# First layer's input kept as (token parity, feature) x 125 instead of feature x 250

**Profiler page.** How to read it: one execution, slowest core, us unless ns; L and a number is a source line. 1 busy time by engine, 2 the same in 40 slices (tenths; PEclk the granted TensorE clock), 3 DMA queues, 4 the chain that set the end, 5 groups by cost and what they waited for, 6 DMA issues and landing times.

```text
span 1424.7 us, 42213 instructions
## 1 busy us (share of the span) xinstructions
PE 1369.3 (96%) x14349; PEld 954.5 (67%) x14349; DVE 1069.9 (75%) x2394; ACT 976.1 (69%) x1796; POOL 760.0 (53%) x1796
## 2 busy tenths in 40 slices
PE   4999999999999999999999999999999999999996
PEld 2457667677677766767767676776776776677664
DVE  3677877877777787887787787788778778778742
ACT  1467676777777777777777777777777777777662
POOL 2455555555555555555555555555555555555331
PEclk9899999999999999999999999999999999999996
DMA  2222222222212212222221221221222222122100
GB/s 64 63 63 64 47 57 64 52 48 64 60 43 61 64 45 57 64 49 51 64 58 43 63 63 46 57 64 46 54 64 55 46 63 63 44 60 58 33 7 6
DMA packets 108042, 76.07 MB, mean 53 GB/s; under 512 B 56389, under 2 KB 107846, under 8 KB 108010
## 3 DMA queue, kind: packets, MB, share of 16 engines
q1 hardware_dynamic: 108010, 75.65, 22.7%
HBM read 51.52 MB, written 24.06 MB: 53 GB/s over the span
## 4 chain that ended last, share of the span: by engine, by line
PE 91%; issue 3%; DMA 2%; SPq 1%; DVE 1%; ACT 1%; POOL 1%; POOLq 0%; DVEq 0%; ACTq 0%
PE o_bank L415 17%; PE exp_bank L399 12%; PE m L641 9%; PE max_bank L384 8%; PE m L454 5%; PE m L587 4%; PE m L519 4%; PE m L424 4%; PE m L566 4%; PE m L509 4%; PE m L426 3%; PE m L554 3%; PE m L464 2%; PE m L494 2%; PE m L634 2%
## 5 line engine op out<-in xcount | busy, mean ns | idle before, releaser
L819 DVE TENSOR_REDUCE neg_max<-max_bank 125x4 f32<-125x1000 f32 x512 | 612.0, 1195 | 53.9 <-PE max_bank L384 43.1
L666 ACT ACTIVATE probs<-exp_bank 125x1000 f32<-125x1000 f32 x512 | 513.0, 1002 | 143.0 <-PE exp_bank L399 142.7
L415 PE MATMUL o_bank<-probs,v_aug 125*32 125x250 f32 x4096 | 273.4, 380 | 0.0
L399 PE MATMUL exp_bank<-q_stack,k_stack 51*125 51x250 bf16 (+1 forms) x2048 | 219.4, 293 | 6.4 <-issue 4.1
L384 PE MATMUL max_bank<-k_stack,q_stack 48*125 48x250 bf16 x2048 | 198.3, 271 | 5.9 <-DMA k_stack<-k_parts 4.2
L1011 POOL TENSOR_TENSOR st<-st,minus_half 125x2 f32<-125x2 f32 (+1 forms) x192 | 175.6, 915 | 15.1
L399 PEld LDWEIGHTS exp_bank<-q_stack,k_stack 51*125 51x125 bf16 (+1 forms) x2048 | 97.6, 131 | 102.5 <-issue 78.5
L415 PEld LDWEIGHTS o_bank<-probs,v_aug 125*32 125x32 f32 x4096 | 118.8, 110 | 66.3 <-issue 32.5
L1043 POOL TENSOR_TENSOR z_parts<-z_rest,z_parts 128x500 bf16<-128x500 f32 x64 | 68.4, 1068 | 168.8 <-DVE z_parts L853 168.8
L1025 POOL TENSOR_TENSOR sh_parts<-neg_max,one 125x16 bf16<-125x16 f32 x128 | 27.6, 216 | 227.7 <-DVE neg_max L819 225.7
L641 PE MATMUL m<-x_rows,w_sb 128*128 128x250 f32 x512 | 145.7, 408 | 1.5 <-ACT x_rows L730 0.8
(11 more groups left out here) (113 smaller groups left out, 2455.1 us busy)
## 6 DMA issues: line engine op xcount, KB each, us to landing
x_in<-x SPq DMA_DIRECT2D x64, 187.5 KB
k_parts<-z_parts SPq DMA_DIRECT2D x128, 93.8 KB, 3.0
k_stack<-k_parts SPq DMA_DIRECT2D x128, 93.8 KB
k_stack<-k_parts SPq DMA_DIRECT2D x128, 62.5 KB
q_parts<-z_parts SPq DMA_DIRECT2D x64, 93.8 KB, 2.4
q_stack<-q_parts SPq DMA_DIRECT2D x128, 46.9 KB
q_stack<-shift_parts SPq DMA_DIRECT2D x256, 5.9 KB
q_stack<-q_parts SPq DMA_DIRECT2D x128, 31.2 KB
```

What stands on the lines that cost most here:

```text
L399: last = pe.matmul(exp_bank[0:P, m, kt * NT:(kt + 1) * NT], k_stack[k][at:at + rows, side, pair, kt * P:(kt + 1) * P], q_stack[k][at:at + ...
L415: last = pe.matmul(o_bank[32 * j:32 * j + 32, side * NT:(side + 1) * NT], v_aug[k][:, side * R + kt, head, :], probs[:, head, kt, :], star ...
L666: act.activation(probs[:, head:head + 2].rearrange("p h k q -> p h (k q)"), exp_bank[0:P, :, 0:R * NT], ACT.Exp, scale=SCALE).then_inc(exp ...
L819: dve.tensor_reduce(neg_max[:, side].rearrange("p r (m g) -> p m r g", g=PAIRS)[:, :, :, pair], max_bank[0:P, :, 0:R * NT].rearrange("p m ...
```

**Old kernel.**

| what | before |
|---|---|
| time, median of 3 (lowest to highest) | 1428.93 us (1428.75 to 1432.65) |
| profiled execution: its own time, its span | 1426.53 us, 1424.7 us |
| TensorE matmul busy (PE) | 1369.3 us, 96% |
| TensorE weight load busy (PEld) | 954.5 us, 67% |
| VectorE busy (DVE) | 1069.9 us, 75% |
| ScalarE busy (ACT) | 976.1 us, 69% |
| GpSimd busy (POOL) | 760.0 us, 53% |
| share of TensorE in the chain that ended last | 91% |
| mean granted clock of TensorE | 0.987 |

**Reference program.**

```python
xn = (xcat - mu) * rsqrt(var + 1e-5) * ln_g + ln_b
q = x1 @ Wq.T + bq          # x1: the first section
k = x2 @ Wk.T + bk          # x2: the second section, then the third
v = x2 @ Wv.T + bv
dots = einsum('bhid,bhjd->bhij', q, k) * dim ** -0.5      # 8 heads of 8
out = einsum('bhij,bhjd->bhid', softmax(dots), v) @ Wo.T + bo
# the sum of the two cross attentions, then x + attention(layernorm(x)),
# then x + expert_ffn(layernorm(x)), one of 32 experts for each token
```

**Modification.** The transposed input `x1T` becomes 128 x 3 x 125: rows 0 to 63 hold the features of the even tokens, rows 64 to 127 those of the odd ones, and the ones row goes. The six transpositions of a batch become three of 128 columns each. The q and k products have 64 rows, 64 output columns and 125 moving columns each; they lie on four quarters of the array and write two banks. The v products take 64 rows each, on two row halves. The biases of q and k are added where the result is read, and the bias of v after the attention. The weights are loaded twice, once for each row half. The v products move from slot 6 to slot 10, the second layer's q-k product from slot 1 to slot 0, where it is cut in two, and the first sum of the norm of the next input from slot 0 to slot 14 of the iteration before. The copy of v is four instructions instead of two, and the stores of the parts are six of 250-byte runs instead of three of 500-byte runs.

```diff
-        m0 = bank("m0")
-        m1 = bank("m1")
-        m2 = bank("m2")
+        m = ctx.enter_context(nc.psum_tensor("m", [128, 3, 512], F32))
+        m0, m1, m2 = m[:, 0], m[:, 1], m[:, 2]
...
-        x1T = sb("x1T", [D + 1, 3, NT])
-        z_parts = sb("z_parts", [128, 6, NT], BF16)
+        x1T = sb("x1T", [R * D, 3, P])
+        z_parts = sb("z_parts", [128, 3, R, 2, P], BF16)
...
-                    sp.dma_start(q_parts.rearrange("a r c -> r a c"), z_parts[0:D, 0:3, :]).then_inc(parts_stored, 16)
+                    for r in range(R):
+                        tokens = slice(r * P, (r + 1) * P)
+                        sp.dma_start(q_parts[:, :, tokens].rearrange("a r c -> r a c"),
+                                     z_parts[0:D, :, r, 0, :]).then_inc(parts_stored, 16)
...
+                    if slot == 0 and on("E"):
+                        wait(pe, h2_ready, e)
+                        if on("A"):
+                            wait(pe, v_taken, a)
+                        wait(pe, x2T_taken, e + 1)
+                        pe.matmul(m2[0:D + 1, 0:P], a2_sb[:], x2T[:, 0:P], start=True, stop=True)
                     if slot == 0 and on("A"):
-                        wait(pe, xT_kv_taken, a + 1)
-                        wait(pe, xT_q_taken, a + 1)
+                        wait(pe, xT_taken, a + 1)
                         wait(pe, y_ready, f)
-                        wait(pe, v_taken, a)
-                        for i, (w, section) in enumerate((("q1", 0), ("q1", 0), ("k1", 1), ("k1", 2))):
-                            half = i % 2
-                            last = pe.matmul(m0[D * half:D * half + D, (i // 2) * NT:(i // 2 + 1) * NT],
-                                             weight(w), x1T[:, section, :], start=True, stop=True,
-                                             skip_group_check=True)
+                    if slot == 0 and on("E"):
+                        pe.matmul(m2[0:D + 1, P:NT], a2_sb[:], x2T[:, P:NT], start=True, stop=True).then_inc(qk2_ready, 1)
+                    if slot == 0 and on("A"):
+                        for product in range(2):
+                            for h in range(2):
+                                for r in range(R):
+                                    w, section = ("q1", 0) if h == 0 else (("k1", 1), ("k1", 2))[product]
+                                    last = pe.matmul(m[D * h:D * h + D, r, product * P:(product + 1) * P],
+                                                     pair_weight(w, r), x1T[r * D:(r + 1) * D, section, :],
+                                                     start=True, stop=True, skip_group_check=True)
                         last.then_inc(z_ready, 1)
...
-                    if slot == 6 and on("A"):
...
-                        for j in range(SIDES * R):
-                            last = pe.matmul(m0[0:P, j * D:(j + 1) * D], x1T[:, 1 + j // R, (j % R) * P:(j % R + 1) * P],
-                                             weight("v1"), start=True, stop=True)
+                    if slot == 10 and on("A"):
+                        if on("B"):
+                            wait(pe, shT_taken[0], b + 1)
+                        if on("C"):
+                            wait(pe, shT_taken[1], c + 1)
+                        if on("D"):
+                            wait(pe, h1_taken, d + 1)
+                        if on("E"):
+                            wait(pe, p2T_taken, e + 1)
+                        wait(pe, z_rest_ready, a + 1)
+                        for side in range(SIDES):
+                            for r in range(R):
+                                last = pe.matmul(m[0:P, 1 + r, side * D:(side + 1) * D],
+                                                 x1T[r * D:(r + 1) * D, 1 + side, :], pair_weight("v1", r),
+                                                 start=True, stop=True)
                         last.then_inc(v_ready, 1)
...
                     if slot == 11:
                         if on("E"):
                             wait(pe, p2T_taken, e + 1)
+                            if on("A"):
+                                wait(pe, v_taken, a + 1)
```

More of the change, by code:

```diff
@@ L94, in audio_tower_kernel @@
         o_bank = bank("o_bank")
-        m0 = bank("m0")
-        m1 = bank("m1")
-        m2 = bank("m2")
+        m = ctx.enter_context(nc.psum_tensor("m", [128, 3, 512], F32))
+        m0, m1, m2 = m[:, 0], m[:, 1], m[:, 2]
         w_sb = sb("w_sb", [D + 1, W65_COLS])
-        gb_sb = sb("gb_sb", [D, 2])
+        gb_sb = sb("gb_sb", [R * D, 2])
+        w_pair = sb("w_pair", [R * D, 3 * D])
+        qk_bias = sb("qk_bias", [2 * D, 1])
+        v_bias = sb("v_bias", [D, 1])
+        v_bias2 = sb("v_bias2", [D, 1])
         w1_sb = sb("w1_sb", [128, EXPERTS * HID])
@@ L127, in audio_tower_kernel @@
         st1 = sb("st1", [P, 5, 3 * R])
-        x1T = sb("x1T", [D + 1, 3, NT])
-        z_parts = sb("z_parts", [128, 6, NT], BF16)
-        z_rest = sb("z_rest", [128, 2, NT])
+        x1T = sb("x1T", [R * D, 3, P])
+        z_parts = sb("z_parts", [128, 3, R, 2, P], BF16)
+        z_rest = sb("z_rest", [128, R, 2, P])
         q_stack = [sb(f"q_stack{i}", [128, PAIRS, NT], BF16) for i in range(BUFS)]
         k_stack = [sb(f"k_stack{i}", [128, SIDES, PAIRS, NT], BF16) for i in range(BUFS)]
-        v_aug = [sb(f"v_aug{i}", [P, SIDES * R, HEADS, 32]) for i in range(BUFS)]
+        v_aug = [sb(f"v_aug{i}", [P, R * SIDES, HEADS, 32]) for i in range(BUFS)]
         neg_max = sb("neg_max", [P, SIDES, R, HEADS])
@@ L281, in weight, with pair_weight @@
             return w_sb[:, lo:hi]
+        def pair_weight(name, r):
+            lo, hi = COLS[name]
+            return w_pair[r * D:(r + 1) * D, lo:hi]
         block = ctx.enter_context(nc.Block())
@@ L313, in _ @@
             load_x(0)
-            for dst, src in ((id32[:], ident), (gb_sb[:], ln_gb), (w_sb[:], w65),
+            for dst, src in ((id32[:], ident), (gb_sb[0:D], ln_gb), (gb_sb[D:], ln_gb),
+                             (w_pair[0:D], w65[0:D, 0:3 * D]), (w_pair[D:], w65[0:D, 0:3 * D]),
+                             (qk_bias[:], w65[D:D + 1, 0:2 * D].rearrange("o c -> c o")),
+                             (v_bias[:], w65[D:D + 1, 2 * D:3 * D].rearrange("o c -> c o")), (w_sb[:], w65),
                              (qk2_w_sb[:], qk2_w.rearrange("c (i j) -> c i j", i=2)), (o2_w_sb[:], o2_w)):
@@ L332, in iteration @@
                     wait(sp, z_low, a + 1)
-                    sp.dma_start(q_parts.rearrange("a r c -> r a c"), z_parts[0:D, 0:3, :]).then_inc(parts_stored, 16)
-                    for side in range(SIDES):
-                        sp.dma_start(k_parts[side].rearrange("a r c -> r a c"),
-                                     z_parts[D * side:D * side + D, 3:6, :]).then_inc(parts_stored, 16)
+                    for r in range(R):
[3 more added lines that the diff above has]
+                        for side in range(SIDES):
+                            sp.dma_start(k_parts[side, :, :, tokens].rearrange("a r c -> r a c"),
+                                         z_parts[D:2 * D, :, r, side, :]).then_inc(parts_stored, 16)
                 if on("N") and not (isinstance(n, int) and n + 1 == BATCH):
@@ L415, in pv @@
                         last = pe.matmul(o_bank[32 * j:32 * j + 32, side * NT:(side + 1) * NT],
-                                         v_aug[k][:, side * R + kt, head, :], probs[:, head, kt, :],
+                                         v_aug[k][:, kt * SIDES + side, head, :], probs[:, head, kt, :],
                                          start=(half == 0 and kt == 0), stop=(half == 1 and kt == R - 1),
@@ L457, in iteration @@
-                        last.then_inc(z_ready, 1)
[L458 to L464, removed]
+                    if slot == 0 and on("E"):
+                        pe.matmul(m2[0:D + 1, P:NT], a2_sb[:], x2T[:, P:NT], start=True, stop=True).then_inc(qk2_ready, 1)
@@ L526, in iteration @@
                         wait(pe, sh_low[0], b + 1)
-                        if on("C"):
-                            wait(pe, shT_taken[1], c + 1)
+                        if on("A"):
+                            wait(pe, z_rest_ready, a + 1)
                         if on("D"):
                             wait(pe, onT_taken, d + 1)
-                        shift_turn(0)
+                        shift_turn(0, m1)
                     if slot == 8:
@@ L556, in iteration @@
                         last.then_inc(h1_ready, 1)
+                    if slot == 10 and on("A"):
+                        if on("B"):
+                            wait(pe, shT_taken[0], b + 1)
+                        if on("C"):
+                            wait(pe, shT_taken[1], c + 1)
+                        if on("D"):
+                            wait(pe, h1_taken, d + 1)
+                        if on("E"):
+                            wait(pe, p2T_taken, e + 1)
+                        wait(pe, z_rest_ready, a + 1)
```

(78 more changed lines are left out.)

39 lines of the change are left out of this document (14 added, 25 removed).

**Effect.** The kernel now needs 2.9% more time.

The changed kernel takes 1470.22 us, median of 4 (1467.13 to 1476.80); the kernel before, on the same chip, 1429.37 us. The ratio is 1.0287, with a 95% interval of 1.0244 to 1.0330. The forecast was 1390 us, with 1352 to 1418 as its range.

The account below looks back on a forecast made before the run. TensorE was taken to bound the kernel (busy 295.9 of 300 us); 1.0 us saved less 0.4 us returned per batch, 64 batches, with 1 or 2 us at the start, gave about 38 us off 1429: 1390 us, range 1352 to 1418.

Parts of the forecast that it names:

- TensorE time taken out of an iteration comes off the end: Steady state: TensorE, busy 295.9 of 300 us, binds, so its savings shorten the kernel unless something else is waited for.
- v, forecast as 0.35 us saved: The v products on TensorE: 1.09 us, held by their loads, become 0.75 on two row halves, saving 0.35 us a batch.
- the wait for the copy in slot 10: Slot 10: TensorE waits for the copy of v, behind exponentials of 1.00 us, perhaps 0.1 to 0.3 us.
- q and k, forecast as 0.25 us saved: The q and k products on TensorE: 1.06 us become a guessed 0.8 on four quarters, saving 0.25 us a batch.
- 0.1 us of TensorE: The second layer's product, cut in two, gives back about 0.1 us a batch.
- Transpositions, forecast as 0.4 us saved: Input transpositions on TensorE: 0.59 us for keys and about 0.3 for queries become about 0.5, saving 0.4 us a batch.
- The copy of v, forecast at 0.8 us: The copy of v in slot 10: 0.43 us for two instructions becomes about 0.8 for four.
- One or two us at the start: Small loads at the start of the kernel cost 1 or 2 us in all.
- the stores at nothing: The six stores of the parts have slack, since the DMA share is 0.24; no cost was charged.
- The other side: Slower case: no overlap of quarters and halves, transpositions alone gain 25 us, banks cost; about 1442 us; chance of slower 0.10.
- the turns of the banks: New bank turns: about 0.1 us a batch in the main forecast, 0.6 us an iteration in the slower case.

**Why the prediction was wrong.**

The main cause is the new place of the v products. In slot 6 TensorE had work in front of a VectorE chain that is almost as long; in slot 10 TensorE is the bound. With that move alone, and nothing of the new layout, the old kernel took 1470.2 us against 1427.4 for the old kernel beside it, and an iteration of the pipeline (16 slots) grew from 21.00 to 21.58 us. The changed kernel also took 1470.2 us, but that the two agree is partly chance: its iteration is 21.38 us, and the rest it loses while the pipeline fills, where its sixth iteration starts 17 us later than before in the profiled execution (4 us later with v alone moved).

- **"TensorE time taken out of an iteration comes off the end."** This step failed. It was read from TensorE's 98.6% busy share, which tells what binds now, not by how much the next chain is shorter. The prediction added "as far as nothing else starts to be waited for", and gave that no price. In the old kernel TensorE led from the scores of slot 6 to those of slot 10 by only some 0.43 us: with three quarters of v left out (0.7 us of TensorE) the kernel went to 1408.9 us, 18.6 us less and not 45, and slots 6 to 10 gave back 0.43 us. With one VectorE reduction in slot 2 halved, the changed kernel went from 1470.2 to 1448.4 us, so VectorE was on its path.
- **v, forecast as 0.35 us saved.** The size was right: 0.93 us became 0.58. But out of slot 6 only 0.43 us came back (slots 6 to 10, 5.88 to 5.45 us in the changed kernel), and slot 10 grew by 0.81 us: 0.58 for the products, and waits around them. The prediction priced the wait for the copy in slot 10 (0.1 to 0.3 us) and treated the place itself as neutral. With v put back into slot 6 in the changed kernel, at 0.9 us and without overlap of the halves, the iteration fell from 21.38 to 21.04 us and the time to 1456.4 us. The slower products in the better place won.
- **q and k, forecast as 0.25 us saved.** TensorE took 0.41 us less. Slots 0 to 6 still grew from 7.18 to 7.31 us: the second layer's product and its copy had been put in front, so the remainder of q and k on VectorE started 2.69 us after the scores of slot 0 instead of 2.54 (medians), and all of VectorE's work to slot 8 hangs behind it. With that product put back into slot 1 slots 0 to 6 took 7.12 us and the kernel 1456.2 us. The prediction charged it 0.1 us of TensorE and missed what stands behind it.
- **Transpositions, forecast as 0.4 us saved.** TensorE took 0.40 us less by the groups' starts, 0.34 by the chain of waits, but the steps from slot 12 to 0 fell by only 0.11 (5.40 to 5.29). The pair of the queries had stood in slot 14, ahead of the transposition of the output; without it TensorE waits there for the copy of `outT` on ScalarE, which in the changed kernel ends at 722.92 us (the transposition starts at 722.98). That the wait took the gain is argued from the timeline, not shown by a run.
- **The copy of v, forecast at 0.8 us.** Four instructions took 0.56 us, two had taken 0.43; the product behind it waited for it once in the whole run, for 0.8 us. A minor term, over-sized.
- **"One or two us at the start", and the stores at nothing.** Both failed. The six small stores alone, in the old kernel, cost 12 us in total (1439.4) and nothing in a steady iteration. That a mean DMA share of 0.24 leaves slack held for the steady state alone: while the pipeline fills, each issue of about 0.65 us on SyncE stands in the open. The loads at the start, five more, added 2.8 us (TensorE's first wait was 9.1 instead of 6.3 us).
- **The other side, given as 1442 us.** Its first half, that quarters and halves don't overlap, was wrong. Its second, 0.6 us an iteration for the turns of the banks, is near the 0.55 us that the two new places cost, though the cost was their place and not the banks' turns. It counted nothing at the start and the transpositions' 25 us in full, and so fell 28 us short.

The sum of the steady state: with both places restored, the iteration is 20.83 us, against 21.00 before. So what is left of the change, with v slow in slot 6, is worth about 0.17 us in an iteration, some 11 us in 64, and the two new places cost 0.55 us of it (21.38 less 20.83). No run parts the transpositions, the quarters of q and k, the later biases and the norm's sum in slot 14 from each other. Even then the kernel took 1445.0 us, since the start costs more than that gain. What part of the start, that of the stores included, is DMA and what is the clock was not separated: TensorE was at half clock for 41 us of the first 200 in the changed kernel's profile, 68 with v back in slot 6, 58 with both back, 27 with the small stores alone and 14 before.

**What to carry to other kernels.**

In a software pipeline with fixed orders on every engine, ask of each slot how far the next chain is behind the one that binds; the busy share of the whole doesn't say it. That distance, here 0.43 us of 5.88, caps what a saving in that stretch can be worth, while work moved into a stretch bound by the same engine costs its full length (v alone moved, 0.93 us: that stretch 1.01 us longer). When a layout forces work into another slot or order, price the place and what stands behind it, and count new DMA issues where the pipeline fills, not at their mean load.

The Trainium skill, "TensorEngine Tiling (Array Packing)", section "PSUM Bottleneck", says that "Tiling speeds up TensorE but not PSUM evacuation". This case's trace agrees: q and k went from 1.00 to 0.59 us and v from 0.93 to 0.58, while on VectorE the instruction that reads q and k for their remainder, now with the bias in it, went from 0.68 to 0.74 us, and the copy of v from 0.43 to 0.56.

The same page of the Trainium skill, under "Gotcha 1: PSUM Pressure", says that different row tiles can't use one PSUM bank at the same time. That is a reason for v's two banks, and by the program's order both hold other stages' products in slot 6. No run here overlapped two halves in one bank; the runs with v back kept them apart by a semaphore.

**What the runs showed of the hardware that was not expected.**

Quarters of the array pay even for short products: 16 matmul instructions (the trace has two for each fp32 product) of 64x64 with 125 columns took 0.59 us from start to start, 37 ns each, where 8 on two column halves with 250 columns took 1.00 us, 125 ns each. Two row halves took v from 116 to 73 ns an instruction.

The granted clock of TensorE fell in the middle of the steady state. In the profiled execution of the changed kernel there are three stretches of 6.8 us at half clock (1.2 instead of 2.4 GHz), at 642, 901 and 1161 us from the start. The windows view of the first:

```profile
639.00:642.00 3.00, 2.77 (x24) 2.18 (x25) 2.81 (x7) 1.77 (x4) 2.55 (x4) 0.99 0.03 8
642.00:645.00 3.00, 3.00 (x20) 1.66 (x22) 2.54 (x12) 1.00 (x2) 0.39 (x1) 0.50 0.34 72
645.00:648.00 3.00, 3.00 (x26) 1.33 (x22) 1.88 (x5) 1.73 (x4) 1.71 (x6) 0.50 0.32 69
```

TensorE had been busy for 2.77 of the 3 us ahead of it. The iterations that hold such a stretch take 23.8 us instead of 21.4, so the three cost about 7 us. The kernel before had none between its start and its end, and neither had the one with v alone in slot 10, whose TensorE was nearly as idle (289.6 of 300 us busy, against 287.0). The changed kernel with v back in slots 6 and 7 had one of some 10 us, at 974 us, and the other variants of the changed kernel had none between 200 and 1400 us. What sets them off stays open.
